# Attention and routed experts on one core: value matmuls of the first token tile one step earlier, near values copied ahead of the row maximum, expert weights loaded behind the stacks

## The diff under test

In TensorE's list `values(0)` moves from the third step (behind its exponential step) to the end of the second, behind `pv(0, 0)`. In ScalarE's list `values(0)` moves from behind the exponential of the third step to the second step, behind `first_parts`. In VectorE's list `values(0)` goes ahead of the three row-maximum operations of the third step. In SyncE's list `load_weights` goes from ahead of the first stack load to behind the second.

```diff
@@ SyncE @@
                     load_stage(b)
-                load_weights(b - (NB - 4))
                 if on[2]:
                     n, v, hn, _ = at(2)
                     if on[0]:
...
                         sp.wait_ge(exp_ps, b * NS + 6)
                     sp.wait_ge(parts_out[v][1], hn * 16 + 16)
                     stack(1, v)
+                load_weights(b - (NB - 4))
@@ ScalarE @@
                     if s == 1 and on[3]:
                         first_parts()
-                    if s == 2 and on[2]:
+                    if s == 1 and on[2]:
                         values(0)
                     if s == 2 and on[3]:
                         qk2()
@@ VectorE @@
                     if s == 2:
+                        if on[2]:
+                            values(0)
                         if on[1]:
                             for i in range(3):
                                 row_max_step(1, 0, i)
-                        if on[2]:
-                            values(0)
                         if on[-1]:
                             out_step(0, 0)
```

## The program it belongs to

```python
xn = layernorm(x)
# attention, 16 heads of 8 channels, relative positions clipped to -2..2, causal
scores = (Qh @ Kh.T + Qh . rel_k[idx]) / sqrt(8)
attn = softmax(where(causal, scores, -1e9))
s = (attn @ Vh + attn . rel_v[idx]) @ W_o + b_o
# experts, top 2 of 8, hidden 512
mask = top_k(softmax(xn @ gate_w + gate_b), 2)
g = silu(sum_e mask_e * (relu(xn @ w1[e] + b1[e]) @ w2[e] + b2[e]))
out = x + s * g
```

## Baseline

| | before |
|---|---|
| median of 3 runs | 945.52 us |
| the profiled execution, its own time | 946.02 us |
| its span | 944.2 us |
| granted TensorE clock, mean | 0.959 |
| TensorE matmul busy | 820.4 us (87%) |
| VectorE busy | 663.6 us (70%) |
| ScalarE busy | 500.4 us (53%) |
| GpSimd busy | 555.8 us (59%) |
| attention, one sequence in the steady part (query projection at 402.01 us to the next at 418.18 us) | 16.17 us |
| attention ends, expert tiles begin | about 630 us |

### Its profile

How to read it: one execution, slowest core, us unless ns; L and a number is a source line. 1 busy time by engine, 2 the same in 40 slices (tenths; PEclk the granted TensorE clock), 3 DMA queues, 4 the chain that set the end, 5 groups by cost and what they waited for, 6 DMA issues and landing times. The chain is left out here.

```text
span 944.2 us, 21277 instructions
## 1 busy us (share of the span) xinstructions
PE 820.4 (87%) x7624; PEld 661.8 (70%) x7624; DVE 663.6 (70%) x1391; ACT 500.4 (53%) x918; POOL 555.8 (59%) x834
## 2 busy tenths in 40 slices
PE   2785799999999999999999899869999999999910
PEld 2784566676677677776766676549999999999910
DVE  6548877888888788888887888625555555555538
ACT  1134377777777678777877676623333333333312
POOL 1513377777777677777777776614555555555520
PEclk9999699999999899999999999979999999999965
DMA  8936366676766656776767667676222222222169
GB/s 239 184 102 132 89 141 170 148 178 150 175 155 171 151 133 169 153 175 152 179 148 179 149 163 194 131 203 195 70 75 71 69 76 71 71 74 71 45 252 298
DMA packets 189959, 135.80 MB, mean 144 GB/s; under 512 B 69528, under 2 KB 169144, under 8 KB 189856
## 3 DMA queue, kind: packets, MB, share of 16 engines
q1 hardware_dynamic: 127200, 86.63, 37.2%
q10 hardware_dynamic: 51904, 25.79, 10.8%
q0 software_dynamic: 10752, 22.03, 8.4%
HBM read 80.96 MB, written 52.24 MB: 141 GB/s over the span
## 5 line engine op out<-in xcount | busy, mean ns | idle before, releaser
L993 DVE TENSOR_REDUCE far_top<-ps_max 128x4 f32<-128x1024 f32 (+1 forms) x192 | 234.5, 1222 | 39.2 <-PE ps_max L1195 31.6
L725 ACT ACTIVATE probs<-ps_exp 128x1024 f32<-128x1024 f32 x192 | 196.7, 1024 | 109.1 <-PE ps_exp L1217 64.9
L1433 POOL DMA_INDIRECT outputs_dram<-y_sb,slots x142 | 148.7, 1047 | 134.8 <-DVE y_sb L1528 109.7
L695 POOL DMA_INDIRECT slots_dram<-stage,stage_pos x128 | 125.7, 982 | 59.6 <-issue 53.1
L1469 PEld LDWEIGHTS ps_y<-w_cur,hT 128*128 128x128 f32 x1136 | 137.8, 192 | 3.6
L1469 PE MATMUL ps_y<-w_cur,hT 128*128 128x128 f32 x1136 | 138.1, 275 | 0.0
L1457 PE MATMUL ps_h<-xT,w_cur 128*128 128x256 f32 x568 | 136.6, 384 | 0.0
L1457 PEld LDWEIGHTS ps_h<-xT,w_cur 128*128 128x128 f32 x568 | 103.8, 193 | 11.9 <-ACT xT L1484 0.4
L1491 ACT ACTIVATE hT<-ps_h,w_cur 128x256 f32<-128x256 f32 x142 | 59.6, 470 | 99.0 <-PE ps_h L1457 99.0
L657 POOL TENSOR_TENSOR pv_near<-near_v,p_near 128x144 f32<-128x144 f32 x192 | 78.6, 442 | 32.1 <-ACT p_near L802 31.7
L1521 DVE TENSOR_SCALAR hT<-ps_h,w_cur 128x256 f32<-128x256 f32 x142 | 62.2, 480 | 36.9 <-PE ps_h L1457 36.8
(11 more groups left out here) (160 smaller groups left out, 1441.9 us busy)
## 6 DMA issues: line engine op xcount, KB each, us to landing
parts_dram<-parts ACTq DMA_DIRECT2D x64, 384.0 KB, 6.4
q_st<-parts_dram SPq DMA_DIRECT2D x64, 192.0 KB
k_st<-parts_dram SPq DMA_DIRECT2D x64, 192.0 KB
slots<-slots_dram SPq DMA_DIRECT2D x71, 129.0 KB, 2.2
stage<-xn_dram SPq DMA_DIRECT2D x64, 128.0 KB, 2.4
q_st<-parts_dram SPq DMA_DIRECT2D x64, 96.0 KB
k_st<-parts_dram SPq DMA_DIRECT2D x64, 96.0 KB
xn_dram<-xn_chunk SPq DMA_DIRECT2D x16, 256.0 KB, 6.0
```

The lines of the kernel that those rows point to most:

```text
L695: nc.gpsimd.indirect_dma_start(xd, bass.IndirectOffsetOnAxis(ap=stage_pos[:, t, s:s + 1], axis=0), stage[:, s, t, :], None).then_inc(scatt ...
L725: nc.scalar.activation(probs[s][:], ps_exp[:], ACT.Exp, scale=RS).then_inc(exp_done, 1)
L993: nc.vector.tensor_reduce(far_top[:, t, w * g:w * g + w], ps_max[:].rearrange("p (h k) -> p h k", h=w), AX.X, ALU.max).then_inc(max_rd, 1)
L1433: nc.gpsimd.indirect_dma_start(yd, bass.IndirectOffsetOnAxis(ap=slots[u][:, t, E:].bitcast(U32), axis=0), y_sb[u][:, t, :], None).then_inc ...
```

## Measured

The kernel now needs 3.8% more time.

The changed kernel takes 983.59 us (median of 4 runs, 977.16 to 989.61) against 946.15 us (the median once the kernel before had run a fourth time); the ratio is 1.038, 95% interval 1.034 to 1.043. It is slower by 37 us.

A forecast was written before the change was run, and what follows sets the result against it. The prediction took TensorE to bound the attention stage, its idle time nearly all one wait at the row maximum's turn. It summed 945.5 - 4.5 = 941 us, range 930 to 949.

The forecast's parts named there:

- The bound and its cap: Attention stage: TensorE bounds; removing the whole wait at the row maximum's turn would give back about 22 us over 29 sequences.
- The reordering gives little: Third step on VectorE: reduction slips about 0.6 us, turn gains 0.1 to 0.2 us, for 29 sequences 3 to 6 us.
- Which operation meets GpSimd: VectorE's row maximum, first operation 0.92 us: probably held up by GpSimd before, may meet GpSimd's pause when later.
- The price of the other side: Row maximum, last on VectorE, meets GpSimd's operation every time: 29 times 0.5 us, 958 us; slower by over 1% 0.14.
- The weights behind the stacks: Last sequences only: later expert weight loads take perhaps 1 us off stack waits of 1.9 us in sum.

## Review

### Why the prediction was wrong

**The cause.** The kernel took 983.59 us instead of 946.15 us because VectorE stands behind GpSimd. The change starts GpSimd's near-value products (`pv_near`) 0.6 us later in the 14 sequences with a pad scatter, GpSimd's write of filler rows to the expert tiles: 3.5 instead of 2.9 us after the query projection, with which a sequence begins on TensorE. VectorE's near product (`prod`, keys times queries for one near position), asked for at 4.15 us in both kernels, then isn't let in between them and stands until GpSimd's next operation has run too: 3.14 instead of 1.05 us. This happens in 13 of the 14. The third maximum reduction follows it, so TensorE is idle 2.8 instead of 0.84 us per such sequence, and in eight of the 13 the granted clock drops. It is shown from both sides: the changed kernel with GpSimd's two pad copies moved, so that its products start at 2.7 us, took 940.5 us, with the kernel before at 947.95 us beside it; the kernel before with nothing but five small copies added on GpSimd took 991.8 us, with a near product of 3.15 us.

**The bound and its cap: half right.** The prediction took TensorE for the bound and the wait ahead of the row maximum's turn for nearly all its idle time, and in the kernel before that held. Its cap of 22 us, the whole of this wait, was too high. It is 29 times 0.77 us, a mean over unlike sequences and one long wait of 2.33 us: the turn waited 0.33 us in those without a pad and 0.84 us in those with one, 17.0 us over the last 28 sequences. The gain was read off one sequence with a pad and also multiplied by 29.

**The reordering gives little: right, but it gives nothing at all.** The prediction had the third reduction slip by 0.6 us and the turn gain 0.1 to 0.2 us a sequence, 3 to 6 us in all. In the sequences without a pad the third reduction starts 5.56 instead of 4.79 us after the projection, a slip of 0.77 us, and the row maximum at 7.16 instead of 6.05 us; the other 0.34 us go with the near copy, now ahead of it. Its first operation takes 0.17 instead of 0.72 us, and the turn's wait goes from 0.33 to 0.28 us, at 15.67 us per sequence in both. With VectorE's order changed alone the turn's matmuls waited for nothing in those sequences and they took 15.45 us; with all of the change but VectorE's order they took 15.9 us. So the earlier value work of TensorE and ScalarE gives the gain of VectorE's order back. With the two pad copies moved, so that the collision is gone but for one sequence, the kernel took 940.5 us with the change and 941.65 us without it.

**Which operation meets GpSimd: the step that failed.** The prediction reckoned with VectorE standing behind GpSimd, and with ScalarE's second split coming later. It looked for the meeting at the row maximum, found a pause there, and was right about that operation (0.92 to 0.17 us). It did not carry the delay on, from the split (6.93 instead of 6.32 us after the projection) through GpSimd's scatters into the next sequence, and so put the near product's further stand at nothing; it measured 2.1 us. The near product's 1.04 us before the change, more than twice its 0.48 us elsewhere, already showed that `pv_near` was under it. The Trainium skill, "SBUF — State Buffer", section "Who interferes with whom", says that a VectorE instruction with two SBUF inputs contends with a GpSimd instruction that reads SBUF, while one with at most one SBUF input, outside the two-port modes, does not. The trace agrees with that rule: the near product, with two SBUF inputs, is held, and `s_near` (0.26 us, one input from PSUM) runs its normal time inside the same `pv_near`.

**The price of the other side: too small.** The way to a slower kernel stood at 0.5 us in each of 29 sequences, for the row maximum, and at 958 us (945.5 and 14.5 are 960). The operation that was hit makes TensorE idle some 2 us longer in a sequence with a pad. Over the first 13 of these that is 21 us (from 13.5 to 34.6), and their matmul time grows by another 20 us (from 199.8 to 220.1) for the same work, which goes with the clock: two sequences with the same 2.8 us of idle time took 18.24 us at a granted clock of 1.00 and 20.75 us at 0.84.

**The weights behind the stacks: too small to time.** The prediction gave the later loads of the expert weights perhaps 1 us. TensorE's waits for the stacked operands in the last sequences were 1.9 us before, and the trace after has none between 570 and 672 us. No run isolates this part. From the last query projection to the first turn of the expert tiles it took 68.5 us before and 68.7 us after the change; over all seven kernels traced it took 67.7 to 70.9 us with these loads ahead of the stacks and 67.1 to 70.3 us with them behind.

### What to carry to other kernels

Where two engines can hold each other up, an operation that takes twice its usual time in the profile is a warning: before moving anything, follow each delay through the engine that is "not the bottleneck" into the next pass of the loop, and ask what it will overlap there. Read a pipelined loop by kind of pass, not by one pass or a mean; here the loss was in the 14 passes that carry one scatter more. And test a phase by itself: a few small operations on the suspected engine, added to the kernel that is fast, or moved in the one that is slow, settle it in one pair of runs.

### What the runs showed of the hardware

VectorE did not just wait for the GpSimd operation under way. In the kernel after, in the sequence shown, VectorE's near product was asked for during the second of GpSimd's six near-value products, was passed over by the four that followed and by `rem` (1.11 us), and ran only then: 3.14 us for work of 0.48 us. When it was asked for later it was let in ahead of the sixth product, which then took 0.60 us instead of 0.42: 1.44 us behind the start of `pv_near` it took 0.83 us, 1.23 us behind it 1.04 us, 1.08 us behind it once 1.19 us. At 0.99 us and less it stood 2.8 us or more, and at 1.13 us (the changed kernel with VectorE's order put back) and 1.15 us (that order alone) it stood once each for 2.65 us. So about 0.1 to 0.2 us of phase decides over some 1.5 us, and near the border both outcomes occur. Why VectorE is let in at that one place and not at the earlier ones stays open; no run tells.
